# Values products of layer 2: 65 columns for the low part, and a new table of the order of steps

## What was changed

`v3` holds the column of ones first instead of last, so that ones, first and second part of the values are its first 65 columns. The products of the low part of the probabilities (`part` 1) take these 65 columns alone; those of the high part take all 97 as before. `gather` reads the denominators from column 0. All numbers of the table and of `SHIFTED` are new, `PERIOD` is the same; the last step of a batch, `store`, stands at 319.3 where it stood at 295.3. A part of the table's lines is shown.

```diff
@@ -31,7 +31,7 @@
     SLOPE = [0.2] + [0.01] * (HG + 1)
     GOUT = HG + 1
     WC = D + 2
-    VC = 3 * DH + 1
+    VC, VLOW = 3 * DH + 1, 2 * DH + 1
     BANK = 512
     PARTS = ((0, 0), (0, 1), (1, 0))
     XB, XI, PT, QS = 4, 2, 2, 3
@@ -154,7 +154,7 @@
             return t[:].rearrange("p c (h d) -> p c h d", h=HQ)
 
         def v_part(k):
-            return v3[:, :, :, k * DH:(k + 1) * DH]
+            return v3[:, :, :, 1 + k * DH:1 + (k + 1) * DH]
 
         def tb(g):
             return tb1 if g == 0 else tb3[g % 2] if g < GOUT else tbo
@@ -366,50 +366,51 @@
...
         PERIOD = 55.940
-        SHIFTED = {0: -0.076, 1: -0.048, 2: -0.056, 3: -0.032, 4: -0.017, 27: 0.013, 28: 0.043, 29: 0.048, 30: 0.059, 31: 0.096}
+        SHIFTED = {0: 0.037, 1: -0.127, 2: -0.078, 27: 0.064, 28: 0.08, 29: 0.141, 30: 0.205, 31: 0.118}
...
-            load=(0, 0.000), stats=(0, 12.159, 83.491, 107.843, 181.589, 284.147),
-            aggr=(0, 58.634, 84.698, 108.184, 182.040, 289.312),
...
-            x1=(0, 81.722), wh_hi_part=(0, 90.091), wh=(0, 93.033, 193.069, 198.512, 205.919, 206.802),
...
-            v_a=(0, 127.505), scores=(0, 128.249, 135.317, 148.956, 160.175), v_r=(0, 128.389),
...
-            s_exp=(0, 129.461, 131.021, 141.860, 142.426, 152.761, 153.016, 162.933, 166.607),
-            p_T=(0, 131.040, 132.682, 142.367, 143.796, 153.347, 155.678, 163.634, 170.884),
...
-            pT16_lo=(0, 133.199, 135.214, 145.773, 146.672, 158.890, 159.466, 168.018, 173.880), v_b=(0, 137.463),
-            v_c=(0, 139.217), values=(0, 142.365, 143.797, 154.155, 155.036, 160.391, 165.286, 168.307, 174.156),
-            gather=(0, 147.560, 158.141, 167.678, 175.896), normal=(0, 158.107, 165.391, 167.745, 175.978),
-            x_bo=(0, 167.279), wo_hi_part=(0, 178.123), wo=(0, 178.434), x3=(0, 180.337), st_rows=(0, 187.713),
...
-            f1_hi=(0, 274.535), ffn2_hi_part=(0, 276.912), f1_lo=(0, 277.401), ffn2=(0, 279.149), y=(0, 282.056),
-            y_gamma=(0, 289.670), x_beta=(0, 291.635), final=(0, 295.126), store=(0, 295.339),)
+            load=(0, 0.000), stats=(0, 24.319, 100.116, 116.618, 196.676, 300.284),
+            aggr=(0, 36.397, 100.482, 116.821, 197.465, 305.755),
...
+            x1=(0, 99.212), wh_hi_part=(0, 105.378), wh=(0, 107.926, 209.749, 213.916, 216.002, 223.500),
...
+            stack=(0, 141.300, 148.999, 149.913, 157.834), scores=(0, 143.002, 151.392, 158.831, 172.471),
...
+            s_exp=(0, 144.714, 146.435, 153.500, 155.452, 161.979, 166.185, 174.047, 178.814),
+            p_T=(0, 147.859, 147.905, 154.647, 157.061, 164.600, 168.603, 175.897, 179.541),
...
+            pT16_lo=(0, 150.771, 151.311, 158.280, 158.377, 169.572, 172.250, 180.980, 182.303), v_b=(0, 151.975),
+            v_c=(0, 155.357), values=(0, 155.898, 157.062, 165.847, 165.968, 175.806, 175.806, 182.562, 182.763),
+            gather=(0, 164.178, 170.179, 179.688, 183.305), normal=(0, 169.902, 173.428, 182.373, 188.117),
+            x_bo=(0, 192.671), wo_hi_part=(0, 194.460), wo=(0, 195.098), x3=(0, 195.569), st_rows=(0, 205.390),
...
+            f1_hi=(0, 284.153), f1_lo=(0, 286.661), ffn2_hi_part=(0, 287.225), ffn2=(0, 287.659), y=(0, 290.656),
+            x_beta=(0, 298.830), y_gamma=(0, 306.560), final=(0, 311.691), store=(0, 319.321),)
...
@@ -1015,8 +1016,9 @@
                     for c in range(C):
                         at0 = BV * BANK + ((h % 2) * C + c) * VC
                         for n, (part, kc) in enumerate(((0, 0), (0, 1), (1, 0), (1, 1))):
-                            last = pe.matmul(ps[:, at0:at0 + VC], pT16[h % 2][:, part, kc, blk(c)],
-                                             v3[:, kc, h, :], start=(n == 0), stop=(n == 2 * C - 1))
+                            width = VLOW if part else VC
+                            last = pe.matmul(ps[:, at0:at0 + width], pT16[h % 2][:, part, kc, blk(c)],
+                                             v3[:, kc, h, 0:width], start=(n == 0), stop=(n == 2 * C - 1))
                     last.then_inc(o_done, 1)
 
                 def context_out(_, u, low):
@@ -1263,11 +1265,11 @@
                     if p:
                         dve.wait_ge(normalised, of(u, p - 1, HQ // 2 - 1))
                     o = ps[:, BV * BANK:BV * BANK + 2 * C * VC].rearrange("p (g v) -> p g v", v=VC)
-                    dve.reciprocal(rden[:], o[:, :, 3 * DH])
+                    dve.reciprocal(rden[:], o[:, :, 0])
                     for hh in range(2):
                         last = dve.tensor_reduce(
                             out=two_heads(p)[:, hh], axis=AX.X, op=ALU.add,
-                            in_=o[:, hh * C:hh * C + C, 0:3 * DH].rearrange("p c (t d) -> p c d t", t=3))
+                            in_=o[:, hh * C:hh * C + C, 1:VC].rearrange("p c (t d) -> p c d t", t=3))
                     last.then_inc(o_used, 1)
 
                 def ffn_sum(_, u):
```

More of the change, by code:

```diff
@@ L368, in adj_preln_kernel @@
         PERIOD = 55.940
-        SHIFTED = {0: -0.076, 1: -0.048, 2: -0.056, 3: -0.032, 4: -0.017, 27: 0.013, 28: 0.043, 29: 0.048, 30: 0.059, 31: 0.096}
+        SHIFTED = {0: 0.037, 1: -0.127, 2: -0.078, 27: 0.064, 28: 0.08, 29: 0.141, 30: 0.205, 31: 0.118}
         AT = dict(
-            load=(0, 0.000), stats=(0, 12.159, 83.491, 107.843, 181.589, 284.147),
-            aggr=(0, 58.634, 84.698, 108.184, 182.040, 289.312),
[L373 to L377, removed]
-            x1=(0, 81.722), wh_hi_part=(0, 90.091), wh=(0, 93.033, 193.069, 198.512, 205.919, 206.802),
[L379 to L394, removed]
-            v_a=(0, 127.505), scores=(0, 128.249, 135.317, 148.956, 160.175), v_r=(0, 128.389),
-            smin=(0, 128.802, 129.242, 137.849, 142.233, 149.440, 149.985, 161.317, 164.499),
-            s_exp=(0, 129.461, 131.021, 141.860, 142.426, 152.761, 153.016, 162.933, 166.607),
-            p_T=(0, 131.040, 132.682, 142.367, 143.796, 153.347, 155.678, 163.634, 170.884),
-            pT16_hi=(0, 133.148, 133.148, 143.133, 144.002, 155.683, 157.771, 164.820, 173.251),
-            pT16_lo=(0, 133.199, 135.214, 145.773, 146.672, 158.890, 159.466, 168.018, 173.880), v_b=(0, 137.463),
-            v_c=(0, 139.217), values=(0, 142.365, 143.797, 154.155, 155.036, 160.391, 165.286, 168.307, 174.156),
-            gather=(0, 147.560, 158.141, 167.678, 175.896), normal=(0, 158.107, 165.391, 167.745, 175.978),
-            x_bo=(0, 167.279), wo_hi_part=(0, 178.123), wo=(0, 178.434), x3=(0, 180.337), st_rows=(0, 187.713),
[L404 to L410, removed]
-            f1_hi=(0, 274.535), ffn2_hi_part=(0, 276.912), f1_lo=(0, 277.401), ffn2=(0, 279.149), y=(0, 282.056),
-            y_gamma=(0, 289.670), x_beta=(0, 291.635), final=(0, 295.126), store=(0, 295.339),)
@@ new lines, in adj_preln_kernel @@
+            load=(0, 0.000), stats=(0, 24.319, 100.116, 116.618, 196.676, 300.284),
+            aggr=(0, 36.397, 100.482, 116.821, 197.465, 305.755),
+            inv_std=(0, 70.603, 101.306, 120.178, 197.768, 308.604), rows=(0, 76.436, 102.184, 120.737, 200.305),
+            rows_T=(0, 83.244, 103.448, 122.753, 188.402, 200.706, 279.131),
+            rows_hi=(0, 86.298, 105.313, 123.312, 188.737, 201.689, 279.685),
+            rows_lo=(0, 87.111, 106.120, 124.837, 193.902, 202.097, 279.902), mj_hi_part=(0, 91.725), mj=(0, 91.780),
@@ new lines, in adj_preln_kernel @@
+            mj_hi=(0, 94.318), mi=(0, 95.124), mj_lo=(0, 96.013), x_deg=(0, 96.462), amj=(0, 96.698), x_mi=(0, 97.430),
+            x1=(0, 99.212), wh_hi_part=(0, 105.378), wh=(0, 107.926, 209.749, 213.916, 216.002, 223.500),
+            cols=(0, 108.508, 209.178, None, None, None, 257.420),
+            spread=(0, 109.348, None, None, None, None, 262.900),
+            tmin=(0, 109.775, 212.839, 215.712, 223.813, 235.671, 263.592),
+            top=(0, 111.058, 214.120, 221.244, 226.910, 236.386, 263.802),
@@ new lines, in adj_preln_kernel @@
+            leaky=(0, 111.470, 212.986, 222.112, 226.973, 239.407, 264.278),
+            peak=(0, 111.896, 214.291, 222.853, 227.442, 237.801, 264.271),
+            wh_hi=(0, 111.983, 211.895, 215.371, 221.845, 224.701, 259.353),
+            exps=(0, 112.064, 112.117, 215.584, 217.161, 224.314, 226.540, 228.500, 231.044, 240.698, 241.402, 264.539, 265.025),
+            wh_lo=(0, 112.218, 215.779, 220.105, 223.389, 226.228, 259.849),
+            probs_T=(0, 112.794, 224.304, 227.974, 235.555, 246.877, 267.506),
@@ new lines, in adj_preln_kernel @@
+            probs_hi=(0, 113.065, 225.411, 229.019, 237.722, 250.352, 268.167),
+            attend_hi_part=(0, 113.810, None, None, None, None, 270.307),
+            probs_lo=(0, 114.545, 226.625, 229.618, 238.346, 250.411, 269.347),
+            inv_sum=(0, 115.111, 222.685, 227.219, 234.639, 242.598, 265.429),
+            attend=(0, 115.158, 227.364, 232.173, 239.599, 251.283, 271.444), x2=(0, 116.560), q_hi_part=(0, 124.611),
```

(18 more changed lines are left out.)

## What the kernel has to compute

```python
def _L2_gnn_ref(h, adj, Wq, bq, Wk, bk, Wv, bv, Wo, bo):
    ...
    q = split_heads(h @ Wq.T + bq)
    k = split_heads(h @ Wk.T + bk)
    v = split_heads(h @ Wv.T + bv)
    scale = 1.0 / np.sqrt(D_HEAD)
    scores = jnp.einsum('bhqd,bhkd->bhqk', q, k) * scale
    mask = (adj == 0)[None, None, :, :]
    scores = jnp.where(mask, -jnp.inf, scores)
    attn = jax.nn.softmax(scores, axis=-1)
    out = jnp.einsum('bhqk,bhkd->bhqd', attn, v)
    out = out.transpose(0, 2, 1, 3).reshape(b, n, D_MODEL)
    return out @ Wo.T + bo

h = jnp.maximum(_layernorm(x, axis=-1), 0.0)
x = x + _L0_gnn_ref(h, adj, L0_gnn_W, L0_gnn_b)
h = jnp.maximum(_layernorm(x, axis=-1), 0.0)
x = x + _L1_gnn_ref(h, adj, L1_gnn_W, L1_gnn_a_src, L1_gnn_a_dst)
h = jnp.maximum(_layernorm(x, axis=-1), 0.0)
x = x + _L2_gnn_ref(h, adj, ...)
h = jnp.maximum(_layernorm(x, axis=-1), 0.0)
x = x + _L3_gnn_ref(h, adj, ...)
```

## The kernel as it stood

| | before |
|---|---|
| median time | 1843.18 us (3 runs, 1842.8 to 1845.47) |
| the profiled execution: its time, its span | 1847.85 us, 1846.0 us |
| PE (TensorE) busy | 1684.7 us, 91% of the span |
| PEld (weight loads, beside PE) | 1628.5 us, 88% |
| DVE (VectorE) | 1621.6 us, 88% |
| ACT (ScalarE) | 1535.8 us, 83% |
| POOL (GpSimd) | 868.2 us, 47% |

### Profiler output for the unedited kernel

The page is one execution under the profiler, slowest core; times in us unless marked ns, Lnnn a source line. Parts: engine busy times, 40 slices in busy tenths (PEclk is TensorE's granted clock), DMA queues, the critical chain, the costliest instruction groups (busy, mean ns, idle before and its releaser), DMA issues. The chain is left out here.

```text
span 1846.0 us, 44959 instructions
## 1 busy us (share of the span) xinstructions
PE 1684.7 (91%) x14856; PEld 1628.5 (88%) x14856; DVE 1621.6 (88%) x5359; ACT 1535.8 (83%) x3634; POOL 868.2 (47%) x1492
## 2 busy tenths in 40 slices
PE   0577999999999999999999999999999999999984
PEld 0467999999999999999999999999999999999884
DVE  6357899999999999999999999999999999999863
ACT  2247888889998888899988889999888899998873
POOL 4113455545444555554445555544455555444443
PEclk9778999999999999999999999999999999999997
DMA  5011222211222222112222221122222211212200
GB/s 168 32 60 53 75 82 81 81 57 59 67 63 81 82 81 78 53 63 63 70 82 81 81 72 61 59 64 71 81 81 81 76 62 59 66 58 76 76 18 12
DMA packets 101863, 127.71 MB, mean 69 GB/s; under 512 B 16640, under 2 KB 89344, under 8 KB 101632
## 3 DMA queue, kind: packets, MB, share of 16 engines
q1 hardware_dynamic: 101632, 124.85, 21.4%
HBM read 82.71 MB, written 42.07 MB: 68 GB/s over the span
## 5 line engine op out<-in xcount | busy, mean ns | idle before, releaser
L588 POOL TENSOR_SCALAR ea<-ea,rs 128x256 f32<-128x256 f32 x256 | 134.5, 537 | 477.1 <-DVE rs L1204 472.6
L764 ACT ACTIVATE pb<-lg,hmin 128x256 f32<-128x256 f32 x512 | 231.4, 516 | 68.3 <-DVE hmin L1250 68.1
L1250 DVE CUSTOM_DVE_ANT_0 lg<-ps,maskp 128x256 f32<-128x256 f32 x512 | 191.0, 415 | 34.0 <-PE ps L1001 33.5
L811 PE MATMUL ps<-pT,whs 128*128 128x256 f32 x1536 | 212.7, 288 | 6.6 <-DVE fu L1220 4.4
L811 PE MATMUL ps<-wh,hT 128*128 128x256 f32 x1536 | 211.8, 288 | 0.9 <-DVE cols L1147 0.9
L811 PE MATMUL ps<-wout,hid 128*128 128x256 f32 x1536 | 212.4, 288 | 0.1
L811 PEld LDWEIGHTS ps<-pT,whs 128*128 128x128 f32 x1536 | 191.6, 190 | 15.0 <-issue 7.1
L811 PEld LDWEIGHTS ps<-wh,hT 128*128 128x128 f32 x1536 | 194.5, 193 | 1.3 <-DVE cols L1147 1.3
L811 PEld LDWEIGHTS ps<-wout,hid 128*128 128x128 f32 x1536 | 192.6, 192 | 0.4 <-POOL hid L608 0.4
L1258 DVE TENSOR_TENSOR pT<-ps,pT 128x512 f16<-128x512 f32 x256 | 171.8, 683 | 14.2 <-ACT pT L772 13.0
L608 POOL TENSOR_TENSOR hid<-fu,hid 128x512 fp32r<-128x512 f32 x128 | 172.6, 1349 | 21.4 <-ACT hid L778 17.9
(11 more groups left out here) (190 smaller groups left out, 4771.3 us busy)
## 6 DMA issues: line engine op xcount, KB each, us to landing
stacks<-qk_dram SPq DMA_DIRECT2D x768, 64.0 KB, 2.0
qk_dram<-hT SPq DMA_DIRECT2D x32, 512.0 KB, 2.6
qk_dram<-wp SPq DMA_DIRECT2D x32, 512.0 KB, 2.6
tbc<-t_dram SPq DMA_DIRECT2D x32, 512.0 KB, 3.9
xin<-x_in SPq DMA_DIRECT2D x32, 256.0 KB, 4.2
out<-xs SPq DMA_DIRECT2D x32, 256.0 KB, 2.3
t_dram<-st_rows SPq DMA_DIRECT2D x128, 1.0 KB
xs<-a_heads SPq DMA_DIRECT2D x4, 128.0 KB, 6.2
```

The lines of the kernel that those rows point to most:

```text
L588: last = pool.tensor_scalar(ea(g)[:, c, :], ea(g)[:, c, :], rs[g][:, c:c + 1], 1.0, ALU.mult, ALU.mult)
L764: last = act.activation(pb[h % 2][:, c, :], lg[h % 2][:, c, :], ACT.Exp, bias=hmin[h % 2][:, c:c + 1], scale=-1.0)
L811: last = pe.matmul(dst, lhs(a, t), rhs(b, t), start=(not low and opens and n == 1), stop=(low is not False and closes and n == terms * len ...
L1250: last = dve.tensor_tensor_reduce(out=lg[h % 2][:, c, :], in0=bank(head_bank(h))[:, c, :], in1=maskp[:, c, :], scale=-SCALE, scalar=3.0e38 ...
```

## On the chip

Slower: a run takes 2.4% more time than it did.

| | before | after |
|---|---|---|
| median time | 1842.99 us (4 runs) | 1888.15 us (4 runs, 1883.87 to 1888.88) |
| ratio, 95% interval | | 1.0244 [1.0217, 1.0272] |
| the profiled execution: its time, its span | 1847.85, 1846.0 us | 1887.48, 1885.6 us |
| PE busy | 1684.7 us | 1670.1 us |
| DVE busy | 1621.6 us | 1644.8 us |

What follows compares the result with a forecast made beforehand. The prediction took TensorE to bound the full stretches. From 1843 us it took 9 us for the narrower products and 2 us for the refitted table, giving 1832 us, range 1817 to 1847.

Steps and rivals of the forecast that it cites:

- TensorE bounds the full stretches: Between 700 and 1100 us TensorE, busy for 388.82 of 400 us, was taken to set the time.
- The price of the narrowing: Products of probabilities with values: half drop to 65 columns, 13.6 us by columns, counted as 9 us of gain.
- The table: Refitted order of steps: moves no arithmetic, can only alter waits; 2 us of gain, with a wide spread.
- The other side: Deeper new order makes TensorE wait for VectorE's low parts: 21 us more against 9 saved, 1855 us; slower had chance 0.17.

## Looking back

### Why the prediction was wrong

**What happened.** 1832 us was forecast (1817 to 1847) and 1888 us measured. The new table of the order of steps made the whole loss: with its order alone, and all products at 97 columns, the kernel took 1886.8 us, 2.3% over the one before; with the narrowing alone, in the old order, it took 1844.6 us, the same as before (0.9998). In the new order TensorE stands still for 23.9 of 400 us in place of 11.2. The largest part of it comes from meetings of GpSimd and VectorE: the order sets GpSimd's third part of the values (1.14 us) and its addition of b2 (two instructions, 1.85 us) beside small operations of VectorE that read two tensors in SBUF, and VectorE is held until the GpSimd instruction that it met ends. A subtraction of 128 x 2 numbers takes 0.93 us in the mean in place of 0.28, one masked minimum of a batch 0.95 in place of 0.42, and the operand that TensorE waits for stands behind each. With these two GpSimd operations cut to a few columns the new order took 1851.3 us (37 us less, the subtraction at 0.16 us, the waits for GpSimd's other results unchanged); the same cut in the old order left it at 1842.2 us, the same as the kernel before. A second part is a wait of 1.0 us in each batch for GpSimd's low part of the last head's hidden rows, which comes straight ahead of the product that needs it, and which is itself late by some 0.5 us, as GpSimd's operation before it is held by one of VectorE's: with that operation cut for this head the time was 1866.5 us, 22 us less. The two gains were measured one at a time, and together they are more than the 45 us lost. The new order also did away with two waits of the old one (23.7 us for VectorE's low part of the probabilities, and 18.1 for ScalarE, now 2.3 and 6.8). The first of these stood behind a hold as well: in the old order a masked minimum took 1.52 us in each of 30 batches, beside GpSimd's addition of bo. So the new order traded one hold ahead of an operand of TensorE's for two.

The Trainium skill, SBUF — State Buffer, "Who interferes with whom", says that a VectorE instruction with two SBUF inputs contends with a GpSimd instruction that reads SBUF, that the port pair which the two share is an exclusive lock, where the order of issue decides who blocks, and that a VectorE instruction with at most one SBUF input doesn't contend outside the two-port modes. The trace agrees: the subtraction that began 0.15 us after GpSimd's operation ended 0.02 us after it, while a subtraction with one input in PSUM took its usual 0.68 us beside the addition of b2. It agrees on the order of issue too: a GpSimd instruction that began 0.12 us after VectorE's addition to x took 0.80 us in place of 0.26, straight ahead of the low part of the last head's hidden rows.

**"TensorE bounds the full stretches."** This is the step that failed first. It was read off TensorE's 97% busy share in the even stretch. With 1,024 products left out of the old kernel, 44 us of TensorE's work by an estimate of 43 ns each, the time fell by 5 us: TensorE's busy time fell by 28 us and its idle time grew by 20, mostly in waits for ScalarE (18.1 to 27.2 us) and for VectorE's elu (4.4 to 10.6). VectorE is busy for 376 of the same 400 us, ScalarE for 358, and the steps of a batch go back and forth between them, so TensorE's work between two meetings is partly paid as waiting at the next. Which links close the chain that sets the period in the old order was not taken apart further.

**The price of the narrowing.** Products of 65 columns were counted at 9 us of gain, nearly all of it at the end. The term was near at the engine and wrong at the end. Sixteen products took 0.76 us in place of 0.86, so 0.10 us x 4 pairs of heads x 32 batches gives 12.8 us, near what the columns had promised (13.6 us), and the weight load did not become a floor (TensorE's busy time fell by 11.6 us in the old order). But of the 9 us that I counted nothing arrived at the end: the narrowing alone came to 0.9998 of the time before (interval from -0.16% to +0.12%). "Nearly all of it should reach the end, as TensorE stands still for only 11 us in 400" was the wrong inference: little idle time does not say that the work is on the path.

**The table.** The new order was counted at 2 us of gain, as "it can only alter waits". This is the term that missed by most: alone it was a loss of 2.3%, some 43 us. What was overlooked is that an order also decides which operations of VectorE and GpSimd run side by side, and so how long VectorE's operations are, not only when they start. VectorE's busy time grew by 23 us with the same instructions. That VectorE, busy for 376 of 400 us, is too full to let many more waits go was said; it should have been read as a reason why added time there costs.

**The other side.** The strongest way to a slower kernel was said to be that TensorE waits for VectorE's low parts, is idle for 4.2% in place of 2.8%, and takes 1855 us. Three of the four new waits are for low parts of VectorE's, so the kind was right; but the idle time went to 6.0%, the reason given was the depth of the new order and not the holds, and the fourth wait, for GpSimd, was not thought of. At 0.17 the chance of slower was too low for a table in which every number had changed, over a pipeline in which three engines are over 85% busy in the even stretch.

**My own theory on the way.** Moving two operations of VectorE up by one place, so that TensorE's late operands come ahead of the held subtraction and of a less urgent one, was expected to give back 38 us; it gave 16, although the two waits together fell by some 1.3 us in each batch of the even stretch. TensorE's idle time fell by 28 us in all, but its same products were busy for 15 us longer. A wait that goes from the list is not yet a shorter period; where the rest went was not isolated.

### What to carry to other kernels

When several engines are about 90% busy or more in the same stretch, don't price a change by the busiest one: leave out the work in question for one run, and see what the end gives back before counting on any part of it. When an order of steps is fitted anew, look in the new trace for instructions that became longer with the same shape; here 128 x 2 subtractions with two SBUF inputs were the telltale, and they count as busy, so that no list of waits shows them. A model that fits such an order needs to know which GpSimd and VectorE operations must not stand side by side ahead of an operand that another engine waits for. Look for such holds in the kernel before as well: here it had one of 1.1 us a batch, which no run has yet taken away in the old order.

### What the runs showed of the hardware

The length of a held operation follows GpSimd's and not its own size: 1.01 us for a subtraction of 128 x 2 numbers, ending within 0.02 us of GpSimd's operation, and 0.16 us with that one cut. It goes the other way too: a GpSimd instruction of 0.26 us took 0.80 where VectorE's addition with two SBUF inputs had begun 0.12 us before it. Products of 65 columns of bf16 against f16 weights follow one another faster than those of 97: sixteen alternating ones took 0.76 us, sixteen of 97 columns 0.86 us, so the spacing was still set by the columns at 65, at least in the main.
